# Four-stage graph network kernel: GRU end and first projection in halves, bias on VectorE, rounding of x and convolution's relu on ScalarE, weighted features rounded by branch, new order

## The diff under test

The GRU's candidate sum, tanh, product and output, the transposes of y and its statistics work on halves of 256 columns; the second half of y is turned into another PSUM bank. The transposes of x signal by tile, the copies of x and the projections go by two tiles (in the last attention layer still by three and one). The sum of x and the bias moves from GpSimd to VectorE. The rounding of x and the two relus behind the convolution move from VectorE to ScalarE. The rounding of the weighted features and their rest are done for each branch (x, y) by itself. The step lists of TensorE, ScalarE and VectorE are rearranged: in the first layer the scores come ahead of the convolution, masks and minus masks are made in VectorE's list between the exponentials' products of the first layer instead of beside the attention of graph 0, and many smaller moves follow.

```diff
-        g1 = Attention(0, "g1", True, G1_SCALAR, ln0, ln1, (range(3), range(3, 4)))
-        g3 = Attention(1, "g3", False, G3_SCALAR, ln2, ln3, (rest, first))
+        g1 = Attention(0, "g1", True, G1_SCALAR, ln0, ln1, (range(2), range(2, 4)), (0, 1, 2, 3))
+        g3 = Attention(1, "g3", False, G3_SCALAR, ln2, ln3, (rest, first), (1, 2, 3, 0))
...
-            def transpose_y(b):
-                pe.wait_ge(y_ready, b + 1)
-                for t in range(NT):
-                    mm = pe.transpose(bank_d[:, t * P:(t + 1) * P], yT[:, t * P:(t + 1) * P], ident)
+            def transpose_y(b, k):
+                pe.wait_ge(y_ready, 2 * b + k + 1)
+                for t in range(2 * k, 2 * k + 2):
+                    mm = pe.transpose((bank_d, bank_a)[k][:, (t % 2) * P:(t % 2 + 1) * P], yT[:, t * P:(t + 1) * P], ident)
                 mm.then_inc(yt_done, 1)
 
 
-            def transpose_x(g, c, k, bank):
-
-                m, part = graphs[c], g.before.parts[k]
-                pe.wait_ge(g.before.out, g.before.tiles(c, k))
-                for t in part:
-                    at = (t - part.start) * P
-                    mm = pe.transpose(bank[:, at:at + P], m.x_in[:, t, :], ident)
-                mm.then_inc(g.xt_done, 1)
+            def transpose_x(g, c, lo, hi, bank):
+
+                m = graphs[c]
+                for t in range(lo, hi):
+                    at = (t - lo) * P
+                    pe.wait_ge(g.before.out, g.normed_to(c, t))
+                    pe.transpose(bank[:, at:at + P], m.x_in[:, t, :], ident).then_inc(g.xt_done, 1)
...
-                pe.wait_ge(g.xt_ready, g.before.count(c, min(k, len(g.before.parts) - 1)))
                 for t in piece:
+                    pe.wait_ge(g.xt_ready, g.turned_to(c, t))
...
-                pe.wait_ge(g.hi_ready, c + 1)
-                pe.wait_ge(g.lo_ready, c + 1)
+                pe.wait_ge(g.hi_ready, 2 * (c + 1))
+                pe.wait_ge(g.lo_ready, 2 * (c + 1))
...
+            scores0(0)
             conv1(0)
-            scores0(0)
-            scores0(1)
+            conv1(1)
             messages(0)
             messages(1)
-            conv1(1)
-            conv2(0, 0, 5)
+            scores0(1)
...
+            conv2(0, 0, 9)
...
             conv2(1, 11, 17)
             left_row(g1, 0, 2, gat_bank[1])
+            pe.wait_ge(g1.t_ready, 1)
+            left_row(g1, 0, 3, gat_bank[0])
             gate_hn_x(1)
+            gate_r_x(1)
             gate_z_x(1)
-            gate_r_x(1)
-            left_row(g1, 0, 3, gat_bank[0])
             gate_z_conv(1)
+            gate_z_nm(1)
             gate_r_conv(1)
             gate_r_nm(1)
-            gate_z_nm(1)
             gate_in_conv(1)
             gate_in_nm(1)
             mask_sums(g1, 0, 3)
             mask_sums(g1, 0, 2)
+            mask_sums(g1, 0, 1)
             mask_sums(g1, 0, 0)
-            mask_sums(g1, 0, 1)
-            transpose_y(1)
+            head_sums(g1, 0, 2)
+            transpose_y(1, 0)
+            transpose_y(1, 1)
+            head_sums(g1, 0, 0)
             head_sums(g1, 0, 3)
-            head_sums(g1, 0, 2)
-            head_sums(g1, 0, 0)
             head_sums(g1, 0, 1, last=True)
-            transpose_x(g1, 1, 0, bank_a)
+            transpose_x(g1, 1, 0, 2, bank_b)
+            transpose_x(g1, 1, 2, 4, bank_c)
             project(g1, 1, 0, bank_a)
             project(g1, 1, 1, bank_b)
+            pe.wait_ge(g1.proj_sb, 3)
+            left_scores(g1, 1, bank_a)
+            turn_max(g1, 1, bank_b)
+            spread_max(g1, 1, bank_b)
             l2_bias(0, bank_d)
-            turn_max(g1, 1, bank_b)
-            left_scores(g1, 1, bank_a)
...
+            def round_x(b):
+                act.wait_ge(x_in[b], 16)
+                act.activation(graphs[b].x_hi, graphs[b].xT, ACT.Copy).then_inc(x_hi_ready, 1)
+
+            def relu_conv(b):
+
+                act.wait_ge(pre_ready, b + 1)
+                act.activation(xc_hi[:, :], xc, ACT.Relu, bias=bn_sh[:, 1:2]).then_inc(xc_ready, 1)
+                act.activation(xc, xc, ACT.Relu, bias=bn_sh[:, 1:2]).then_inc(xc_ready, 1)
...
-            def candidate(b):
-                act.wait_ge(v_ready, b + 1)
-                act.activation(cand[:, :], u, ACT.Tanh, bias=cols[:, 10:11]).then_inc(cand_ready, 1)
-
-
-            def turned_x(g, c, k, bank):
-                part = g.before.parts[k]
-                act.wait_ge(g.xt_done, g.before.count(c, k))
-                act.activation(graphs[c].xt[:, part.start * P:part.stop * P], bank[:, 0:len(part) * P],
-                               ACT.Copy).then_inc(g.xt_ready, 1)
+            def candidate(b, k):
+                side = slice(k * N // 2, (k + 1) * N // 2)
+                act.wait_ge(v_ready, 2 * b + k + 1)
+                act.activation(cand[:, side], u[:, side], ACT.Tanh, bias=cols[:, 10:11]).then_inc(cand_ready, 1)
+
+
+            def turned_x(g, c, lo, hi, bank):
+                act.wait_ge(g.xt_done, g.turned_to(c, hi - 1))
+                act.activation(graphs[c].xt[:, lo * P:hi * P], bank[:, 0:(hi - lo) * P],
+                               ACT.Copy).then_inc(g.xt_ready, hi - lo)
...
-            def round_xy(g, c):
-                act.wait_ge(g.xw_ready, c + 1)
-                act.wait_ge(g.yw_ready, c + 1)
-                act.activation(graphs[c].xy_hi, graphs[c].xy, ACT.Copy).then_inc(g.hi_ready, 1)
+            def round_xy(g, c, side):
+                part = slice(side * HC, (side + 1) * HC)
+                act.wait_ge((g.xw_ready, g.yw_ready)[side], c + 1)
+                act.wait_ge(g.exp_ready, 3 * c + 1 + side)
+                act.activation(graphs[c].xy_hi[:, :, :, part], graphs[c].xy[:, :, :, part], ACT.Copy).then_inc(g.hi_ready, 1)
...
-            def add_bias(c):
-                m = graphs[c]
-                pool.wait_ge(ln0.out, ln0.tiles(c, 0))
-                pool.wait_ge(rows_in, 16)
-                pool.tensor_tensor(m.xb, m.x_in, bias1.unsqueeze(1).to_broadcast([P, NT, D]), ALU.add).then_inc(xb_ready, 1)
...
-            def gru_candidate(b):
-
+            def gru_candidate(b, k):
+                side = slice(k * N // 2, (k + 1) * N // 2)
                 dve.wait_ge(in_done, b + 1)
                 dve.wait_ge(u_ready, b + 1)
-                dve.tensor_tensor(u, bank_c, u, ALU.add).then_inc(v_ready, 1)
+                dve.tensor_tensor(u[:, side], bank_c[:, side], u[:, side], ALU.add).then_inc(v_ready, 1)
...
-            def gru_new(b):
-                dve.wait_ge(cand_ready, b + 1)
+            def gru_new(b, k):
+                side = slice(k * N // 2, (k + 1) * N // 2)
+                dve.wait_ge(cand_ready, 2 * b + k + 1)
                 dve.wait_ge(bz_ready, 2 * (b + 1))
-                dve.tensor_tensor(u, cand[:, :], bz, ALU.mult).then_inc(m_ready, 1)
-
-            def gru_out(b):
-                dve.wait_ge(m_ready, b + 1)
-                dve.scalar_tensor_tensor(yT[:, :], ax, 0.5, u, ALU.mult, ALU.add).then_inc(y_ready, 1)
+                dve.tensor_tensor(u[:, side], cand[:, side], bz[:, side], ALU.mult).then_inc(m_ready, 1)
+
+            def gru_out(b, k):
+                side = slice(k * N // 2, (k + 1) * N // 2)
+                dve.wait_ge(m_ready, 2 * b + k + 1)
+                dve.scalar_tensor_tensor(yT[:, side], ax[:, side], 0.5, u[:, side], ALU.mult, ALU.add).then_inc(y_ready, 1)
...
-            def split_xy(g, c):
+            def split_xy(g, c, side, at):
                 m = graphs[c]
-                dve.wait_ge(g.hi_ready, c + 1)
-                dve.tensor_tensor(m.xy_lo.rearrange("p t h e -> p (t h e)"), m.xy.rearrange("p t h e -> p (t h e)"),
-                                   m.xy_hi.rearrange("p t h e -> p (t h e)"), ALU.subtract).then_inc(g.lo_ready, 1)
+                part = slice(side * HC, (side + 1) * HC)
+                dve.wait_ge(g.hi_ready, 2 * c + at + 1)
+                dve.tensor_tensor(m.xy_lo[:, :, :, part], m.xy[:, :, :, part], m.xy_hi[:, :, :, part],
+                                  ALU.subtract).then_inc(g.lo_ready, 1)
...
+            def add_bias(c):
+                m = graphs[c]
+                dve.wait_ge(ln0.out, ln0.tiles(c, 0))
+                dve.wait_ge(rows_in, 16)
+                dve.tensor_tensor(m.xb, m.x_in, bias1.unsqueeze(1).to_broadcast([P, NT, D]), ALU.add).then_inc(xb_ready, 1)
...
-                return bank_d[:, t * P:(t + 1) * P]
+                return (bank_d, bank_a)[t // 2][:, (t % 2) * P:(t % 2 + 1) * P]
...
+            def y_stats(b, k):
+                dve.wait_ge(yt_done, 2 * b + k + 1)
+                for t in range(2 * k, 2 * k + 2):
+                    dve.bn_stats(graphs[b].stats[:, t, :], y_tile(t)).then_inc(ln0.stat, 1)
...
             norm_shifts()
-            round_x(0)
+            side_parts(0)
+            left_side(0)
+            right_side(0)
             round_h(0)
-            rest_x(0)
             rest_h(0)
             split_weights(0)
             split_weights(1)
```

(167 more changed lines are left out.)

202 lines of the change are left out of this document (97 added, 105 removed).

## The computation

```python
# layer 0, for each graph: x is 512 x 128, adj is 512 x 512
h      = relu(bn1(conv1(x)));  x_conv = relu(bn2(conv2(h, 17 taps)) + x)
s      = x @ w_se.T + b_se;    A = exp(-|s_i - s_j|^2) * adj
x_nmp  = A @ relu(x @ w_msg.T + b_msg)
r, z   = sigmoid(gates of [x_conv, x_nmp] and x)
n      = tanh(gi_n + r * gh_n)
x      = layernorm(x + (1 - z) * n + z * x)
# layer 1 (and 3, without the edge term, bias and leaky_relu of the end), 4 heads of 32
h      = x @ W_proj.T
e      = leaky_relu(s_left[i] + s_right[j] + adj[i, j] * we, 0.2), masked by adj
x      = layernorm(x + leaky_relu(x + softmax(e) @ h + bias, 0.5))
```

## Baseline

| | |
|---|---|
| median of 3 runs | 141.11 us (140.88 to 141.84) |
| profiled execution | 141.13 us, of which the span shown is 139.3 us |
| spans of the 8 cores | 137.7 to 139.3 us |
| mean granted TensorE clock of the cores | 0.929 to 0.962 |
| busy share TensorE / VectorE / ScalarE / GpSimd | 81% / 77% / 55% / 23% |
| share of the chain that ended last, TensorE / VectorE / ScalarE | 50% / 22% / 13% |

### Its profile

One profiled execution on the slowest core, in us unless ns is written; L12 is line 12 of the kernel. 1 busy time (PEld: TensorE's weight loads), 2 busy tenths in 40 slices (PEclk: granted clock), 3 DMA queues, 4 the chain that ended last, 5 costly groups with the idle time before them and its releaser, 6 DMA issues.

```text
span 139.3 us, 2880 instructions; the slowest of 8 cores (137.7 to 139.3 us)
## 1 busy us (share of the span) xinstructions
PE 112.9 (81%) x1052; PEld 83.2 (60%) x1052; DVE 107.4 (77%) x304; ACT 76.5 (55%) x143; POOL 32.0 (23%) x54
## 2 busy tenths in 40 slices
PE   0599999999999998999696787998972996959600
PEld 0238888658758575877596336696441774959500
DVE  0268999798796658298959999688887986499893
ACT  4069754138320155999301569963398984999100
POOL 6800000600002500300030280461123230402531
PEclk9999999999999999999999985699998579999975
DMA  4999991930000000000000000000000000000103
GB/s 123 194 262 229 352 251 55 297 86 0 0 0 0 0 5 0 2 0 0 0 5 0 2 5 0 0 5 0 0 5 0 0 0 2 5 2 5 38 0 113
DMA packets 5837, 7.11 MB, mean 51 GB/s; under 512 B 403, under 2 KB 4160, under 8 KB 5824
## 3 DMA queue, kind: packets, MB, share of 16 engines
q1 hardware_dynamic: 5824, 6.93, 18.0%
HBM read 6.41 MB, written 0.52 MB: 50 GB/s over the span
## 4 chain that ended last, share of the span: by engine, by line
PE 50%; DVE 22%; ACT 13%; issue 7%; POOL 3%; DMA 3%; POOLq 1%; SPq 0%; DVEq 0%; ACTq 0%
ACT big L840 7%; PE bank_b L311 5%; PE bank_b L313 5%; PE bank_b L312 5%; PE gat_ps L508 4%; PE bank_c L367 3%; DMA wf<-in_weights 3%; DVE stats L1165 3%; POOL rs L980 2%; DVE early L1176 2%; DVE early L1310 2%; ACT early L832 2%; PE bank_a L319 1%; ACT early L816 1%; PE bank_c L453 1%
## 5 line engine op out<-in xcount | busy, mean ns | idle before, releaser
L978 POOL TENSOR_SCALAR rs<-mv 128x1 f32<-128x1 f32 (+3 forms) x14 | 4.9, 352 | 61.1 <-DVE mv L1170 61.0
L508 PE MATMUL gat_ps<-early,big 128*128 128x66 f16 x512 | 16.4, 193 | 0.1
L508 PEld LDWEIGHTS gat_ps<-early,big 128*128 128x128 fp8e5 x512 | 15.8, 97 | 0.8 <-DVE big L1254 0.4
L311 PE MATMUL bank_b<-rounded,w_hi 128*128 128x512 f32 x36 | 15.7, 436 | 0.0
L312 PE MATMUL bank_b<-rounded,w_hi 128*128 128x512 f32 x36 | 14.2, 395 | 0.0
L313 PE MATMUL bank_b<-rounded,w_lo 128*128 128x512 f32 x36 | 14.2, 394 | 0.0
L1254 DVE TENSOR_TENSOR big<-big,mask 128x512 uint32<-128x512 uint32 x16 | 10.5, 684 | 3.0 <-ACT big L840 3.0
L499 PE MATMUL gat_ps<-early,minus_mask 128*128 128x132 f16 x128 | 11.5, 258 | 1.6 <-DVE early L1276 1.6
L499 PEld LDWEIGHTS gat_ps<-early,minus_mask 128*128 128x128 fp8e5 x128 | 10.1, 115 | 3.3 <-issue 3.2
L980 POOL TENSOR_TENSOR rs<-rs,mhalf 128x1 f32<-128x1 f32 (+3 forms) x14 | 10.9, 778 | 1.2
L840 ACT ACTIVATE big<-gat_ps,pb 128x512 fp8e5<-128x512 f32 x16 | 9.9, 720 | 2.1 <-PE gat_ps L477 2.1
(11 more groups left out here) (307 smaller groups left out, 265.1 us busy)
## 6 DMA issues: line engine op xcount, KB each, us to landing
big<-in_adjT SPq DMA_DIRECT2D x2, 1024.0 KB, 13.0
l_w<-in_l_w SPq DMA_DIRECT2D x2, 640.0 KB, 7.0
wf<-in_weights SPq DMA_DIRECT2D x2, 576.0 KB, 10.4
early<-in_xT SPq DMA_DIRECT2D x2, 256.0 KB, 4.7
wf<-in_weights SPq DMA_DIRECT2D x1, 512.0 KB, 8.3
out<-early SPq DMA_DIRECT2D x4, 128.0 KB, 1.9
wf<-in_weights SPq DMA_DIRECT2D x1, 192.0 KB, 3.7
consts<-in_consts SPq DMA_DIRECT2D x1, 137.0 KB, 3.6
```

The source lines that it names most:

```text
L311: pe.matmul(out, w(wc, 0), hi, start=first, stop=False)
L508: mm = pe.matmul(gat_ps[:, it, h * XY:(h + 1) * XY], m.s[:, h, jt, it * P:(it + 1) * P], part[:, jt, h, :], start=False, stop=(jt == NT - ...
L978: pool.tensor_scalar(graphs[b].rs[:, part], graphs[b].mv[:, part, 1], EPS, None, ALU.add).then_inc(ln.ve, 1)
```

## Timing with the edit

New time over old: 0.9879, so faster.

| | before | after |
|---|---|---|
| median, same chip | 141.02 us | 139.54 us (139.20 to 139.78, 4 runs) |
| ratio, 95% interval | | 0.9879 (0.9837 to 0.9921) |
| profiled execution, its slowest span | 141.13 us, 139.3 us | 139.56 us, 137.7 us |
| mean span of the 8 cores | 138.44 us | 136.65 us |
| busy TensorE, VectorE, ScalarE, GpSimd | 112.9, 107.4, 76.5, 32.0 us | 114.3, 106.0, 80.8, 29.5 us |

What follows compares the result with a forecast made beforehand. TensorE was taken to bound the kernel until about 62 us, then a serial chain from GRU end to projection. Terms: -0.95 - 0.4 - 0.3 + 0.6 = about -1.05 us, plus a little for other reorderings: 139.8 us, range 137.6 to 141.9.

Steps and rivals of the forecast that it cites:

- TensorE bounds the kernel to about 62 us: Until about 62 us TensorE is busy 11.50 of 12 us, so taking rounding and relu off VectorE doesn't end the wait.
- 0.4 us from graph 0's way into the first attention: TensorE's idle time before graph 0's transposes of x: 0.4 us counted as saved, guessed by graph 1's sum.
- 0.2 to 0.4 us from masks made earlier: Between graph 0's left row and head maximum, 1.23 us of masks leave; 0.2 to 0.4 us of it shows.
- 0.85 us from turning, copying and projecting x in pieces: Graph 1's chain after LayerNorm: transposes by tile save about 0.4 us, copy in halves 0.25, earlier projection start 0.2.
- 0.1 us from the halves of the GRU's end: Graph 1's transposes of y (0.67 us) could be hidden, but a mask product of 0.68 stays there: 0.1 us counted.
- A charge of 0.6 us: Added cost of 0.6 us: bias on VectorE, split operations' second fixed costs, graph 0's two numerator operations before graph 1's normalisation.
- the strongest way to a slower kernel: Graph 0's numerators hold graph 1's normalisation, bias delays a mask product: chain 2 us longer, about 143 us; slower by over 1%: 0.22.
- other reorderings: The remaining rearrangements, not located: a little gain beyond the sum of about -1.05 us.
- the way of graph 1: Graph 1's serial chain from GRU end through LayerNorm to projection: halving saves about 0.95 us together.

## Looking back

### Why the prediction was close, and where it was wrong

The prediction was 139.8 us, a gain of 1.3 us; the kernel took 139.54 against 141.02 us, ratio 0.9879 (0.9837 to 0.9921). The main cause of the gain is that graph 1 enters its first attention earlier: its steep scores start 2.09 us earlier, while its normalisation ends only 0.39 us earlier (means of the eight cores). This needs both the halves of x and the new lists. With x whole again in the changed kernel the time was 143.79 us, ratio 1.0162; with the halves of x alone in the kernel before it was 141.22 us, no gain (ratio 1.0039).

TensorE's clock blurs such comparisons, as in most traces it falls on some cores in the middle of this stretch. The cores where it stayed full agree with each other within 0.02 us, and they show the two parts by themselves (time from the end of graph 1's GRU, its last output on VectorE):

| kernel | cores at full clock | its steep scores start after | its last head sum ends after |
|---|---|---|---|
| before | 1 | 13.73 us | 25.53 us |
| before, with the halves of x alone | 1 | 13.58 us | 25.36 us |
| changed, x whole, unread matmuls in TensorE's idle time | 3 | 13.40 us | 24.94 us |
| changed | 5 | 11.87 to 11.88 us | 23.41 to 23.43 us |
| changed, graph 0's first numerators behind the normalisation | 5 | 12.17 to 12.18 us | 23.72 to 23.73 us |
| changed, left scores behind the turned maximum | 6 | 11.80 to 11.81 us | 23.40 to 23.41 us |
| changed, the sum of x and the bias on GpSimd | 5 | 11.87 to 11.88 us | 24.07 to 24.09 us |

The halves of x alone are worth 0.2 us here, the rest of the change without them 0.6 us, and both together 2.1 us. Of the new lists the place of graph 0's first numerators gives 0.3 us and TensorE's order nothing. Which other moves carry the rest was not taken apart; one that was not undone alone is graph 1's largest projection, now read ahead of an operation of 0.56 us instead of behind it.

- **TensorE bounds the kernel to about 62 us, so relief for VectorE buys nothing there, and the roundings and relus on ScalarE cost nothing.** The first half holds: from 50 to 62 us VectorE's busy time fell from 8.59 to 5.76 us and TensorE's stayed (11.50, 11.49). The second half failed. A relu behind the convolution takes 0.72 us on ScalarE and took 0.49 on VectorE, there are two in a row, and TensorE now waits 0.51 us for what follows them, on all eight cores, where it waited for nothing before. The prediction put this at nothing. The move was not undone alone, so what it costs in the end is not shown.
- **0.4 us from graph 0's way into the first attention, a guess.** About right. Before, TensorE was idle for 0.32 us ahead of graph 0's transposes of x (mean of the eight cores). This is gone both in the changed kernel and with the halves of x alone, and graph 1's last gate product comes 0.53 and 0.56 us earlier. With x whole in the changed kernel TensorE is idle for 0.46 us ahead of graph 0's projection.
- **0.2 to 0.4 us from masks made earlier.** The traces agree. Before, a mask operation of 1.23 us stood on VectorE ahead of graph 0's head maximum, in the chain that ended last, and TensorE was idle for 0.51 us ahead of the maximum's spread. In the changed kernel this idle time is gone and graph 1's convolution ends 0.98 us earlier (57.53 against 58.51 us); with the halves of x alone 0.46 us of it stayed. The new wait for the relus, 3 us further on, takes as much away again. The masks were not undone alone.
- **0.85 us from turning, copying and projecting x in pieces.** As latency this was right: from the end of the normalisation to the copied projection the lead grew by 1.00 us in the changed kernel and by 0.88 with the halves alone. The step that failed was to add it to the sum as if it held for any lists. With the old lists VectorE still had ten operations of graph 0 to do before it read the projection, and of the 1.44 us at the projection 0.64 were left at the steep scores. In the changed kernel the work ahead is done when the projection comes, the left scores follow it at once, and taking the halves out cost 4.0 us by the ratios (1.0162 less 0.9879, times 141 us). By the table 1.5 us of this is the longer chain. How the rest divides is not shown, but TensorE's granted clock has a large part in it: in the trace with x whole the stretch of the table took 25.63 us on the fastest core, at full clock until 80.4 us, and 29.17 us on the slowest, at half clock from 75.0 to 92.0 us. Eight matmuls that nothing reads in TensorE's idle time gave back 1.0 us (142.31 us, ratio 1.0092), but the clock then fell on five cores from 79.6 us on.
- **0.1 us from the halves of the GRU's end, because a mask product fills the time.** The mask product does stay there, yet in the traces the transposes of y ended 0.46 us earlier by the halves; with the GRU's end whole the kernel took 140.02 us, ratio 0.9913, and the intervals overlap. Mis-sized by some 0.3 us. That two halves cost more of VectorE than one whole is seen: the two outputs took 0.76 us together, the whole one before 0.69. The Trainium skill ("VectorE: DVE Perf Modes", on the TRN2 errata) states that an operation that reads from SBUF pays a fixed extra latency per instruction, which agrees.
- **A charge of 0.6 us for the bias on VectorE, more operations and the numerators ahead of the normalisation.** For the bias and the numerators the traces give the other sign. With the bias on GpSimd the kernel took 139.32 us, ratio 0.9861, the same within its interval. The sum was never free for VectorE: beside it on GpSimd (1.27 us) a VectorE operation took 1.50 us instead of 0.70, and in the kernel before one of 0.56 us took 1.52. The numerators, named as the strongest way to a slower kernel, lie in the time in which VectorE waits for the inverse root (1.48 us in the kernel before); the head sums that they wait for are done 1.45 us earlier. Put back behind the normalisation they gave 140.03 us, ratio 0.9916, and the 0.3 us of the table; the intervals of the two times overlap.
- **Not in the prediction:** the lead is 2.69 us at the last steep score and 1.80 at the end. One cause is that the normalisation of graph 0's first two tiles of the last layer was moved behind everything else; put back, the traces end 0.4 us earlier and the kernel took 139.15 us, ratio 0.9854, which the times alone don't separate. Also left open is which moves in the last attention raised the lead from 2.15 to 3.37 us and let it fall to 2.69 again.

The terms named add up to a gain of 1.05 us; the rest of the 1.3 us was put down to other reorderings, and no row or run shows it. So the time was met in part by luck: the way of graph 1 gained more than was counted and the charge did not exist, against a new wait of 0.51 us on TensorE and 0.9 us given back behind the last steep score.

### What to carry to other kernels

How much an earlier result is worth depends on what its readers still have to do first: look at each engine that reads it, and at what stands before that reader in its list, before a latency is put into a sum. Work that is ready and short belongs into a wait for another engine (here two operations of 0.29 us in a wait of 1.48 us), not behind the operation that waits. An operation that is moved to a less busy engine can still be slower there, and a third engine may wait for it (0.72 against 0.49 us for each of two relus, and 0.51 us of TensorE). Parts of one change can be worth nothing alone and a lot when they are taken out of the whole, so undo a part in the changed kernel and also make it alone in the old one.

### What the runs showed of the hardware

- **TensorE's clock.** The granted clock has two levels here, 1.00 and 0.50 of full speed. The Trainium skill ("TensorE: Matmul & The Clock Gate", on the HAM clock gate) gives these two states as 2.4 and 1.2 GHz, and the same products show them: the left scores took 1.13 us at the full level in the changed kernel and 2.08 at the half. With x whole, TensorE was idle for 1.32 and then 0.84 us, and the clock fell on four of eight cores around 75 us; with matmuls put into this idle time it fell on none before 79.6 us, but on five by 81.1 us.
- **It differs between the cores of one execution.** In the changed kernel the clock fell near 79 us on cores 2, 3 and 4 and on no other before 100 us. From the end of graph 1's GRU to the end of its head sums these three took 24.11 to 24.22 us and the other five 23.41 to 23.43. In the kernel before the clock fell on seven of eight cores, between 81 and 84 us, and the stretch took 25.51 to 26.02 us; on the core where it did not fall it took 25.53. The time is that of the slowest core, and in the changed kernel's trace that was one of the three (core 2, 137.7 us).
- **Where the clock falls, the price goes past the matmuls.** On the slowest core with x whole, ScalarE's copy of the projection waited 1.88 us for TensorE, and VectorE's maximum 2.05 us for that copy. At full clock, with the unread matmuls put in, the same two waits were 1.11 and 1.23 us. The copy in either trace:

```profile
77.00 0.51 ACT L840 ACTIVATE early<-bank_a 128x408 f32<-128x408 f32 x1 [1.88 <-PE bank_a L461]
```

```profile
75.75 0.51 ACT L847 ACTIVATE early<-bank_a 128x408 f32<-128x408 f32 x1 [1.11 <-PE bank_a L466]
```

- **A sum on GpSimd can slow VectorE.** In the kernel before, the sum of x and the bias of graph 1 took 1.59 us on GpSimd, and the VectorE operation beside it took 1.52 us on seven cores and 1.51 on one; with the sum on VectorE (0.68 us) the same operation took 0.56. The slowest core before, then after:

```profile
81.68 1.59 POOL L995 TENSOR_TENSOR early<-early,row_consts 128x512 f32<-128x512 f32 x1
82.16 1.52 DVE L1303 SCALAR_TENSOR_TENSOR early<-early 128x384 f32<-128x384 f32 x1
```

```profile
83.66 0.56 DVE L1338 SCALAR_TENSOR_TENSOR early<-early 128x384 f32<-128x384 f32 x1
```
